# One-hots of the last node's edges in bf16, keys innermost, read by TensorE with a stride

## The diff under test

The ramp becomes a bf16 tile that repeats each of its 128 numbers 32 times. The keys' rows and tiles (`place`) are written as bf16. The one-hots are laid out with the 32 keys of a half innermost, so that all three operands of each compare are bf16 and end in a contiguous run of 32; the number of elements compared is the same. TensorE reads the one-hot of a key, weights and moving values alike, with a step of 32 elements (64 bytes).

```diff
-    ramp_i, ramp = s.sb("ramp_i", [P, P], I32), s.sb("ramp", [P, P])
+    ramp_i, ramp = s.sb("ramp_i", [P, P], I32), s.sb("ramp", [P, P, G // 2], BF16)
...
-    place = s.sb("place", [P, 2, G])
-    row_hot, tile_hot = s.sb("row_hot", [P, G, TP], BF16), s.sb("tile_hot", [P, G, NT], BF16)
+    place = s.sb("place", [P, 2, G], BF16)
+    row_hot, tile_hot = s.sb("row_hot", [P, 2, TP, G // 2], BF16), s.sb("tile_hot", [P, 2, NT, G // 2], BF16)
...
-                for k in range(G // 2 * half, G // 2 * half + G // 2):
-                    ins = nc.tensor.matmul(sums[:], row_hot[:, k, :], tile_hot[:, k, :], start=False, stop=False,
+                for k in range(G // 2):
+                    ins = nc.tensor.matmul(sums[:], row_hot[:, half, :, k], tile_hot[:, half, :, k], start=False, stop=False,
                                            skip_group_check=True)
...
-        nc.vector.tensor_copy(ramp[:], ramp_i[:]).then_inc(ramp_ready, 1)
+        nc.vector.tensor_copy(ramp[:], bc(ramp_i[:].unsqueeze(2), [P, P, G // 2])).then_inc(ramp_ready, 1)
...
-                    wide = [P, G // 2, size]
-                    nc.vector.tensor_tensor(out[:, k], bc(ramp[:, 0:size].unsqueeze(1), wide),
-                                            bc(place[:, what, k].unsqueeze(2), wide), ALU.is_equal).then_inc(made, 1)
+                    nc.vector.tensor_tensor(out[:, half], ramp[:, 0:size, :],
+                                            bc(place[:, what, k].unsqueeze(1), [P, size, G // 2]),
+                                            ALU.is_equal).then_inc(made, 1)
```

## The computation

```python
src = jnp.concatenate([edge_index[0], loops])
dst = jnp.concatenate([edge_index[1], loops])
e = leaky_relu(a_src[src] + a_dst[dst], negative_slope=0.2)
ee = jnp.exp(e - segment_max(e, dst)[dst])
alpha = ee / (segment_sum(ee, dst)[dst] + 1e-16)
agg = segment_sum(h[src] * alpha[:, :, None], dst) + b_gat
```

## Where the time went without the edit

| | |
|---|---|
| median of 3 runs | 6556.88 us (6551.8 to 6565.74) |
| profiled execution | 6571.17 us, span 6569.3 us, mean granted TensorE clock 0.851 |
| busy share of the span | TensorE 81%, VectorE 75%, ScalarE 37%, GpSimd 16% |
| stage `gc` | from about 1042 to 1213 us of the span |
| in that stretch | granted clock 0.50 |
| first and last start of the 18 large compares (two per turn) | 1051.1 and 1200.7 us |

### Its profile

How to read it: one execution, slowest core, us unless ns; L and a number is a source line. 1 busy time by engine, 2 the same in 40 slices (tenths; PEclk the granted TensorE clock), 3 DMA queues, 4 the chain that set the end, 5 groups by cost and what they waited for, 6 DMA issues and landing times. The chain is left out here.

```text
span 6569.3 us, 109379 instructions
## 1 busy us (share of the span) xinstructions
PE 5304.2 (81%) x32505; PEld 3071.1 (47%) x32505; DVE 4933.2 (75%) x13563; ACT 2425.6 (37%) x5684; POOL 1037.3 (16%) x1046
## 2 busy tenths in 40 slices
PE   2465663344559999999999999999999888877868
PEld 1222233222344444444444444444444488866767
DVE  8698998655658888888888888888888544456643
ACT  3323210000215555455454554545555322232333
POOL 2000000487111112111111121111111100002000
PEclk6588885567759999999999999999999855588979
DMA  0000000000001121211212211121111000000000
GB/s 7 2 0 0 0 16 3 3 4 5 3 25 45 43 67 42 55 45 53 55 42 56 55 42 55 43 60 49 45 54 53 21 5 5 4 6 5 0 12 6
DMA packets 202382, 179.08 MB, mean 27 GB/s; under 512 B 45490, under 2 KB 195956, under 8 KB 201460
## 3 DMA queue, kind: packets, MB, share of 16 engines
q1 hardware_dynamic: 192628, 170.53, 9.6%
q0 software_dynamic: 9216, 2.08, 0.5%
HBM read 147.30 MB, written 25.22 MB: 26 GB/s over the span
## 5 line engine op out<-in xcount | busy, mean ns | idle before, releaser
L1643 PE MATMUL me_kv<-me_weight,me_table 128*128 128x484 f32 x4096 | 2076.0, 588 | 0.0
L1914 DVE SCALAR_TENSOR_TENSOR me_weight<-me_d_bank,me_raw 128x484 f32<-128x484 f32 x2048 | 1344.9, 657 | 433.5 <-PE me_d_bank L1634 177.1
L1814 ACT ACTIVATE me_raw<-me_e_bank 128x484 f32<-128x484 f32 x2048 | 1172.5, 573 | 1176.6 <-PE me_e_bank L1626 1149.2
L1643 PEld LDWEIGHTS me_kv<-me_weight,me_table 128*128 128x128 f32 x4096 | 705.1, 190 | 232.2 <-ACT me_kvT L1847 42.1
L1626 PE MATMUL me_e_bank<-me_mov_e,me_pick_e 120*128 120x484 bf16 x2048 | 760.4, 371 | 26.1 <-issue 11.3
L1634 PE MATMUL me_d_bank<-me_mov_d,me_pick_d 128*128 128x484 bf16 x2048 | 756.8, 370 | 0.4 <-DVE me_weight L1914 0.3
L1634 PEld LDWEIGHTS me_d_bank<-me_mov_d,me_pick_d 128*128 128x128 bf16 x2048 | 202.8, 99 | 636.5 <-issue 484.1
L1597 POOL TENSOR_TENSOR me_shift<-me_lowest,me_log_total 121x4 f32<-121x4 f32 x64 | 13.7, 214 | 2606.2 <-ACT me_log_total L1836 2606.2
L1198 PE MATMUL gw_sums<-gw_spread,gw_row_hot 128*121 128x320 f32 x576 | 200.7, 517 | 275.7 <-DVE gw_spread L1247 275.7
L1626 PEld LDWEIGHTS me_e_bank<-me_mov_e,me_pick_e 120*128 120x128 bf16 x2048 | 199.4, 97 | 476.5 <-issue 392.0
L2191 PE MATMUL rc_sum<-rc_a,rc_w 128*128 128x16 bf16 x11568 | 355.7, 174 | 65.8 <-issue 51.5
(11 more groups left out here) (636 smaller groups left out, 9108.5 us busy)
## 6 DMA issues: line engine op xcount, KB each, us to landing
me_mov_e<-me_firsts SPq DMA_DIRECT2D x512, 181.5 KB
me_mov_e<-me_seconds SPq DMA_DIRECT2D x512, 45.4 KB
me_table<-in_memory SPq DMA_DIRECT2D x32, 512.0 KB, 3.9
me_firsts<-me_staged SPq DMA_DIRECT2D x192, 60.5 KB
me_seconds<-me_staged SPq DMA_DIRECT2D x192, 60.5 KB
gw_src_rows<-src_table,gw_src_at POOLq DMA_INDIRECT x144, 2.4
gw_dst_rows<-dst_table,gw_dst_at POOLq DMA_INDIRECT x144, 2.3
gt_dst_i<-in_L_ffn_edge_index SPq DMA_DIRECT2D x1, 1024.0 KB, 5.1
```

The lines of the kernel that those rows point to most:

```text
L1643: ins = nc.tensor.matmul(kv[:, b % 2, 0:TK], table[:, c, :], weight[:, c % 4, :], start=(c == 0), stop=(c == CHUNKS - 1))
L1814: nc.scalar.activation(raw[:, c % 4, :], e_bank[:, c % 2, 0:TK], ACT.Exp).then_inc(exped, 1)
L1914: nc.vector.scalar_tensor_tensor(out=weight[:, c % 4, :], in0=d_bank[:, c % 2, 0:TK], scalar=15.5, in1=raw[:, c % 4, :], op0=ALU.is_le, op ...
```

## On the chip

Run time went down by 0.55%.

| | before | after |
|---|---|---|
| median | 6556.88 us (6545.62 to 6565.74, 5 runs) | 6518.32 us (6517.51 to 6527.46, 5 runs) |
| profiled span | 6569.3 us | 6516.0 us |
| stage: start of the ramp's iota to start of the copy of the sums | 1041.8 to 1209.6 = 167.8 us | 1029.2 to 1163.2 = 134.0 us |
| large compares, first and last start | 1051.1, 1200.7 us | 1040.6, 1149.9 us |
| VectorE's wait for the last sum | 3.6 us | 10.5 us |

The medians lie 38.6 us apart. The ratio over all runs is 0.9945, 95% interval 0.993 to 0.996; by that it is 36 us less (26 to 46 us).

A forecast was written before the change was run, and what follows sets the result against it. The prediction took VectorE to bound the stage counting edges out of the last node: 39 to 46 us off the compares, 2 to 4 us added by the ramp's copy, net 36 to 43 us, so 6519 us, range 6506 to 6542 us.

The forecast's parts named there:

- VectorE bounds the stage and all of its time lies on the path: Stage counting the edges out of the last node: nine turns of about 18 us, each one VectorE chain; TensorE mostly idle.
- the large compare falls to 2.2 to 2.5 us and the small one to 0.69 to 0.77 us: Compares building the one-hots, from 4189 and 1219 ns: 2.2 to 2.55 us saved per half, 39 to 46 us over 18.
- The dear end: Slower 16-bit compare rate: 0.60 ns per element, from a later stage's 1380 ns for 2048 elements with both inputs broadcast.
- the ramp's copy adds 2 to 4 us: The ramp's copy, once, grows 32-fold to 4096 elements: 2 to 4 us added on the path, against 0.23 us.
- 36 to 43 us are left net: Net gain claimed from the compares' 39 to 46 us and the ramp copy's added 2 to 4 us.
- a risk with no row to price it: TensorE's weight columns and moving values now lie 64 bytes apart; a burst may take 6.6 us before TensorE sets the pace.
- The likeliest case: The kernel at 6519 us, with a turn of about 13.2 us; 85% for faster by over 0.2%.
- bursts twice as long: If striding doubles TensorE's bursts: turn 14 us, some 3 us of tail added, about 30 us still gained.
- each load might take four times as long: Strongest way to a slower kernel: 28 us of TensorE work per turn instead of 18, end near 6650 us; slower 8%.
- The sum's middle: Middle of the net gain of 36 to 43 us forecast from the compares and the ramp's copy.

## Review

### Why the gain came, and where the forecast number was right for a partly wrong reason

The main cause: the stage that counts the edges out of the last node fell from 167.8 to 134.0 us, since VectorE's 36 compares, all on its path before, take half the time, because all their operands are 16-bit and run contiguously along the innermost dimension. They gave 18 x (4.189 - 2.176 + 1.219 - 0.685) = 45.8 us. With bf16 but the old layout the compares stayed at 4188 and 1218 ns and the whole kernel at 0.9997 of before (0.9985 to 1.0008). With the new layout but fp32 they stayed at 4188 and 1218 ns too. Only both together give 2176 and 685 ns.

The stage's account:

| term | us |
|---|---|
| 36 compares | -45.8 |
| copy of the ramp, 226 to 2293 ns | +2.1 |
| last wait with unit-step reads, 3.6 to 4.2 us | +0.6 |
| strided reads: the turns | +3.0 |
| strided reads: the last wait, 4.2 to 10.5 us | +6.3 |
| sum | -33.8 |
| measured, 167.8 to 134.0 us | -33.8 |

The two terms of the stride are the difference to a run in which TensorE read weights and moving values with unit step: it had a stage of 124.7 us. With the weights alone strided it was 133.4 us, so 8.7 of the 9.3 us are theirs.

Point by point:

- That VectorE bounds the stage and all of its time lies on the path: right for the kernel before. The 16-bit compares with unit-step reads shortened the stage by 43.1 us.
- That the large compare falls to 2.2 to 2.5 us and the small one to 0.69 to 0.77 us, 39 to 46 us in all: right, at the low end of the durations. The dear end was the rate of a later stage's 16-bit operation (1380 ns for 2048 elements), taken as a model because both its inputs are broadcast, "as here". Here only the place is broadcast; the ramp is stored in full. The operation without broadcasts (1212 ns for 2048) fits: half of 1.043 ns per element over 0.15 us gives 2.17 and 0.69 us. Repeating the place over the outer dimension, in runs of 32, cost nothing visible. Why the later operation is slower is not shown.
- That the ramp's copy adds 2 to 4 us: right, 2.1 us.
- That 36 to 43 us are left net: the step that failed. It left out the cost of the strided reads, which stood beside the sum as a risk with no row to price it. It measured 9.3 us. The likeliest case was told as if TensorE kept its old time, 106 ns a key by its loads; it went to 208 ns.
- That with bursts twice as long the turn is 14 us, with 3 us of tail, and about 30 us are gained: the mechanism that happened. Its turn was a little long (13.3 us: TensorE's 64 x 208 ns). Its tail was short by half: VectorE's last wait grew by 6.9 us, from 3.6 to 10.5 us, as TensorE was still behind with the half before the last as well. The stage gained 33.8 us.
- That each load might take four times as long and the kernel end near 6650 us: did not happen; a load took twice as long.
- The number: 6519 us was forecast and 6518.32 us measured. That closeness is luck. The sum's middle was 39.5 us net, and the number takes off 38. Against the sum, the compares gave 3.3 us more (45.8 for 42.5) and the ramp cost 0.9 us less, while 9.3 us of stride and 0.6 us of last wait were not in it: 33.8 us. The remaining 4.8 us of the medians' difference are not the stage's, and the interval (26 to 46 us) is wider than that.

Two statements of the Trainium skill bear on this. The page "VectorE: DVE Perf Modes", section "What auto-detection actually checks", says that a two-input operation of VectorE reaches twice the rate when every tensor is 16-bit with a step of plus or minus one. The traces agree on both halves of it: 4188 ns with a 16-bit operand of step 0, 4188 ns with unit steps in fp32, 2176 ns with both. The page "SBUF — State Buffer", section "Door 1: The DMA port swizzle", says that SBUF works in 16-byte lines and that accesses reach full bandwidth with at least two hits per line. The traces of TensorE's loads agree in the main: with one line for every element (step 64 bytes) a key took 208 ns, with two hits per line (step 8 bytes) 115 ns, at unit step 105 ns. So two hits per line still cost 10% here. That the limit lies at 16 bytes is not shown, as no step between 8 and 64 bytes was run.

### What to carry to other kernels

To halve an elementwise operation with two inputs on VectorE, look at the innermost dimension of every operand, the broadcast one first: a bf16 value repeated along it (step 0) keeps the fp32 rate, while repeating it along an outer dimension cost nothing visible here. When such a re-layout leaves TensorE to read its weights with a wide step, compare its new time per turn (here 64 x 208 ns = 13.3 us) with what is left of VectorE's turn (12.9 us with unit-step reads), and add the backlog at the end: here the turns lost only 3.0 us and the last wait 6.3 us.

### What the runs showed of the hardware that was not expected

Loads of 121 columns of bf16 weights with a 64-byte step took 208 ns a key at the granted clock of 0.50, which is 2.06 cycles of 1.2 GHz per column; at unit step it was 105 ns (busy time of the 576 loads, 119.7 and 60.2 us). Strided moving values (32 per matmul) added 1.9 us to 576 loads of unit-step weights, hidden behind VectorE, and 0.6 us to the stage where strided weights already made TensorE the slower engine.

The copy of 4096 numbers from int32 to bf16, reading each 32 times with step 0, took 2293 ns, as fast as the same copy to fp32. That is about 0.52 ns per element over 0.15 us, so step 0 in its input did not bring the copy down to the 1.043 ns per element that it held the two-input compare to.

The stages ahead of the change come in two lengths, and the change has no part in it. In the eight traces the ramp's iota started at 1039 to 1043 us four times (the kernel before among them) and at 1029 to 1031 us four times (the changed kernel among them). The two go with the granted clock in the stretch from 200 to 400 us, 0.71 in the four late ones and 0.75 in the four early ones; here of the kernel before, then of the changed one, then of the kernel before with bf16 in the old layout:

```profile
200.00:400.00 200.00, 120.33 (x255) 44.47 (x254) 146.38 (x88) 61.97 (x57) 11.10 (x3) 0.71 0.00 0
```

```profile
200.00:400.00 200.00, 115.78 (x269) 43.21 (x267) 159.41 (x95) 62.21 (x55) 9.66 (x3) 0.75 0.00 0
```

```profile
200.00:400.00 200.00, 116.00 (x269) 43.42 (x269) 158.67 (x94) 62.78 (x57) 10.35 (x3) 0.75 0.00 0
```

The third has the instructions of the first in that stretch and the clock of the second. Of the 53.3 us between the first two spans, 12.6 us are this, 33.8 us are the stage, and 6.9 us lie behind it: from the copy of the sums to the end it is 5359.7 and 5352.8 us, and 5357.1 to 5362.5 us in the six experiments, so the one trace of the changed kernel is the shortest. Whether that is more than scatter stays open, as does why the clock is granted in two ways. An effect of 10 us in this kernel is read from its own stage, not from the whole time.
